# One block for three stages of a decoder layer, and self attention moved amid the context units

## What was changed

The three stages no longer open blocks. Each hands its engine programs to a `Stage`, and one block at the end runs them one after the other on each engine. What the ends of the blocks had ordered is now ordered by waits: VectorE waits for its last sum in stage one and in stage two, the first transfers of stage two wait for the first statistic of the layer norm, TensorE waits for the last projection ahead of stage three, and the big slots of stage one are numbered from the third. In the opening of stage two, the turned queries and keys, the self scores, their maximum, exponential, sum and normalisation of group 0 stand amid the context units; the weights of group 1 are split earlier; the root of the second context pass and its first norm too. The statistics of pass 1 are taken from PSUM, and VectorE's scaling of the cross output is a function of its own, which in the last group stands ahead of the row sums.

```diff
+class Stage:
+    def sync(self, run):
+        self.run_sync = run
...
-        big = lambda *use: order.append((use, sum(k < 3 for _, k in order) % 3))
+        big = lambda *use: order.append((use, (2 + sum(k < 3 for _, k in order)) % 3))
...
-        block = ctx.enter_context(nc.Block())
-        @block.sync
+        @part.sync
...
             outputs_added(STEPS - 1)
+            sl.wait_out(dve, "Wo", STEPS - 1)
...
-        for use in (("X", 0, 0), ("X", 0, 1), ("HT",), ("X", 0, 2), ("P", 0), ("XT", 0, 0), ("X", 1, 0), ("XT", 0, 1), ("X", 1, 1), ("QK", 0), ("X", 1, 2)):
+        for use in (("X", 0, 0), ("X", 0, 1), ("HT",), ("X", 0, 2), ("P", 0), ("XT", 0, 0), ("X", 1, 0), ("QK", 0), ("XT", 0, 1), ("X", 1, 1), ("X", 1, 2)):
             big(*use)
-        small("X", 0, 3), small("V", 0), small("X", 1, 3)
+        small("X", 0, 3), small("SS", 0), small("V", 0), small("X", 1, 3)
...
-            big("C", g, 0, 0), small("SS", g)
+            big("C", g, 0, 0)
+            if g:
+                small("SS", g)
...
         def _(sp):
+            sp.wait_ge(nm["stat_step"], 1)
             sp.dma_start(v0_raw[:], dram["w_first_value"]).then_inc(s["consts_in"], 16)
...
         def _(pool):
+            layernorm_root(pool, nm, LN_ABC, mv, rstd, const)
             pool.memset(ssq[:], 1.0).then_inc(s["memsets"], 1)
-            layernorm_root(pool, nm, LN_ABC, mv, rstd, const)
...
             first_value_weights()
+            pool.wait_ge(s["x_normed"], 2)
+            low_group(pool, wb, 1, "own")
+            self_normed(0)
             x_roots(1, 0)
-            low_group(pool, wb, 1, "own")
+            x_roots(1, 1)
             for g in range(GROUPS):
...
-                if g == 0:
-                    x_roots(1, 1)
                 if g:
+                    self_normed(g)
                     output_weights_low(g - 1)
...
             def inputs_copied(f):
                 sl.wait_full(act, "P", f)
                 ps = at("P", f)
+                if f == 1:
+                    act.wait_ge(s["qk_stat"], 3)
...
             high_group(act, wb, 1, "ctx")
+            sl.wait_full(act, "P", 0)
+            high_group(act, wb, 1, "own")
             x_turned(0, 0)
             x_drained(1, 0)
+            qk_turned(0)
             x_turned(0, 1)
+            self_exp(0)
             x_drained(1, 1)
-            qk_turned(0)
+            x_drained(1, 2)
             first_values_copied()
-            high_group(act, wb, 1, "own")
-            x_drained(1, 2)
             x_drained(1, 3)
...
             def inputs_stats(f):
-                dve.wait_ge(s["qk_copied"], f)
+                if f == 1:
+                    sl.wait_full(dve, "P", f)
+                    rows = [at("P", f)[:, 0, n * P:(n + 1) * P] for n in range(4)] + [qk_raw[:, 1, n] for n in range(4, 6)]
+                else:
+                    dve.wait_ge(s["qk_copied"], f)
+                    rows = [qk_raw[:, f % 2, n] for n in range(6)]
...
             x_normed(0, 1)
+            x_stats(1, 0)
+            self_max(0)
+            x_split(0, 1)
+            qk_split(0)
+            self_sum(0)
             round_fp8_halfway(dve, y_all[:, 1], e_all[:, 1], s["rounded_v"], 0)
             round_fp8_finish(dve, y_all[:, 1], e_all[:, 1], wide_all[:, 1], xq_all[:, 1], s["rounded_v"], 0)
-            x_stats(1, 0)
-            x_split(0, 1)
             x_stats(1, 1)
-            qk_split(0)
             own_tokens(1, x_res, picked, x_own[:, 0])
             x_stats(1, 2)
+            x_normed(1, 0)
             x_stats(1, 3)
             for g in range(GROUPS):
...
                 row_max_joined(g, 1)
+                if g:
+                    cross_scaled(g - 1)
                 if not more:
                     row_sums(g)
                 if g:
                     cross_quantised(g - 1)
+                if g == 0:
+                    inputs_stats(f)
                 if more:
                     row_sums(g)
...
             output_added(GROUPS - 1)
+            sl.wait_out(dve, "PJ", GROUPS - 1)
...
             x_projected(1, 0)
+            qk_turned(0)
             x_turned(0, 1)
+            self_scores(0)
             x_projected(1, 1)
-            qk_turned(0)
+            x_projected(1, 2)
             first_values()
-            x_projected(1, 2)
             x_projected(1, 3)
...
-                if g == 0:
-                    self_scores(g)
                 scores(g, 0, 0)
...
+            attended.wait_out(pe, "PJ", GROUPS - 1)
             for kd in range(KD):
...
+        block = ctx.enter_context(nc.Block())
+        @block.tensor
+        def _(pe):
+            one.run_tensor(pe)
+            two.run_tensor(pe)
+            last.run_tensor(pe)
```

More of the change, by code:

```diff
@@ L63, in flat, with gpsimd, scalar, vector @@
     return t.rearrange(f"p {names} -> p ({names})") if len(t.shape) > 2 else t
+class Stage:
+    def sync(self, run):
+        self.run_sync = run
+    def gpsimd(self, run):
+        self.run_gpsimd = run
+    def scalar(self, run):
+        self.run_scalar = run
+    def vector(self, run):
+        self.run_vector = run
+    def tensor(self, run):
+        self.run_tensor = run
 class Slots:
@@ L153, in fill_array, with attention_abc @@
         pe.matmul(out, ident[:], ident[:], start=True, stop=True)
-def attention_abc(nc, sem, x_res, c, wb, const, dram):
+def attention_abc(part, nc, sem, x_res, c, wb, const, dram):
     with ExitStack() as ctx:
@@ L255, in _ @@
                     load_group(sp, wb, dram, 1)
-        @block.gpsimd
+        @part.gpsimd
         def _(pool):
@@ L319, in _ @@
                 pool.tensor_tensor(rms[:, c4], ss[:, c4], neg_half[:, c4], ALU.pow).then_inc(s["rms_ready"], 1)
-        @block.scalar
+        @part.scalar
         def _(act):
@@ L404, in _ @@
                 act.activation(ogT[0][:, p].rearrange("p t h n -> p (t h n)"), at("oT", STEPS - 1)[:, p], ACT.Copy, scale=gw[:, 0:1]).then_inc(s["ogT_hi"], 1)
-        @block.vector
+        @part.vector
         def _(dve):
@@ L531, in _ @@
             outputs_added(STEPS - 1)
-        @block.tensor
+            sl.wait_out(dve, "Wo", STEPS - 1)
+        @part.tensor
         def _(pe):
@@ L744, in low_group, with attention_two @@
     pool.tensor_tensor(wb["w"][1][:, :, heads], wb["raw"][g % 2][:, :, heads], wb["w"][0][:, :, heads].bitcast(F32), ALU.subtract).then_inc(wb["split_" + part], 1)
-def attention_two(nc, sem, x_res, x_own, c, w_q, wmean, had, wb, const, nm, dram):
+def attention_two(part, nc, sem, x_res, x_own, c, w_q, wmean, had, wb, const, nm, dram):
     with ExitStack() as ctx:
@@ L907, in qk_centred @@
             def qk_centred(f):
+                if f == 1:
+                    pool.wait_ge(s["qk_copied"], f)
                 rows = qk_raw[:, f % 2]
@@ L931, in x_roots, with self_normed @@
                 pool.tensor_tensor(rx[:, t0:t1], ssq[:, t0:t1], neg_half[:, 0:t1 - t0], ALU.pow).then_inc(s["x_rms"], 1)
+            def self_normed(g):
+                pool.wait_ge(s["rsum_self"], g + 1)
+                pool.tensor_tensor(carrier[:], sms[:, 0:1], sms[:, 0:1], ALU.mult)
+                for n in range(HPG):
+                    last = pool.tensor_scalar(probs_s[:, n], probs_s[:, n], sms[:, n:n + 1], 1.0, ALU.mult, ALU.mult)
+                last.then_inc(s["norm_self"], 1)
             def output_weights_low(g):
@@ L1145, in _ @@
                     ternary_clipped(FF_WEIGHTS - 1)
-                self_exp(g)
+                if g:
+                    self_exp(g)
                 cross_exp(g, 0)
@@ L1246, in inputs_stats @@
             def inputs_stats(f):
-                dve.wait_ge(s["qk_copied"], f)
+                if f == 1:
+                    sl.wait_full(dve, "P", f)
[3 more added lines that the diff above has]
+                    rows = [qk_raw[:, f % 2, n] for n in range(6)]
                 for n in range(6):
-                    last = dve.bn_stats(qk_stats[:, n], qk_raw[:, f % 2, n])
+                    last = dve.bn_stats(qk_stats[:, n], rows[n])
                 last.then_inc(s["qk_stat"], 1)
@@ L1293, in self_halfway, with cross_scaled @@
                 round_fp8_halfway(dve, ys[:], es[:], s["rounded_s"], 5 * g)
-            def cross_quantised(g):
+            def cross_scaled(g):
                 sl.wait_full(dve, "OX", g)
@@ L1302, in cross_quantised @@
                 sl.release(last, "OX", g)
+            def cross_quantised(g):
                 sl.wait_out(dve, "OX", g)
@@ L1374, in _ @@
                 f, more, project = g + 1, g + 1 < GROUPS, 0 < g < GROUPS - 1
-                self_max(g)
+                if g:
+                    self_max(g)
                 row_max(g, 0, 0)
@@ L1378, in _ @@
                 row_max_joined(g, 0)
-                self_sum(g)
+                if g:
+                    self_sum(g)
                 row_max(g, 1, 0)
                 if g == 0:
-                    x_normed(1, 0)
                     x_normed(1, 1)
@@ L1393, in _ @@
```

(39 more changed lines are left out.)

## The program it belongs to

```python
x = _layernorm(x + _L0_attn_ref(x, ...))             # gated linear attention with slots, 16 heads, causal
x = _layernorm(x + _L0_xattn_ref(x, ctx_2048, ...))  # stage two, below
x = _layernorm(x + _L0_ffn_ref(x, ...))              # Hadamard-rotated ternary feed-forward

# stage two: 8 groups of 2 query heads; inputs layer-normed and rounded to fp8 per kind
q, qx    = fp8_linear(ln(x), wq), fp8_linear(ln(x), wqx)    # each head normed
k, v     = fp8_linear(ln(x), wk), fp8_linear(ln(x), wv)     # self attention, 256 keys
kx, vx   = ctx @ w_kv_x.T                                    # cross attention, 1601 keys, kx normed
out      = fp8_linear(concat(softmax(q k) v, softmax(qx kx) vx), wproj)
```

## The kernel as it stood

| | before |
|---|---|
| median of 3 runs (lowest, highest) | 418.28 us (417.37, 418.99) |
| the profiled execution: its time, the span of its slowest core | 417.26 us, 415.5 us |
| spans of the eight cores | 409.9 to 415.5 us |
| mean granted TensorE clock, the two dies | 0.980, 0.987 |
| TensorE busy | 373.3 us (90%) |
| VectorE busy | 268.4 us (65%) |
| ScalarE busy | 250.4 us (60%) |
| GpSimd busy | 226.7 us (55%) |
| stage two starts, stage three starts | 124.4 us, 390.3 us |

### One profiled run, no edit

The page is one execution under the profiler, slowest core; times in us unless marked ns, Lnnn a source line. Parts: engine busy times, 40 slices in busy tenths (PEclk is TensorE's granted clock), DMA queues, the critical chain, the costliest instruction groups (busy, mean ns, idle before and its releaser), DMA issues. The chain is left out here.

```text
span 415.5 us, 6902 instructions; the slowest of 8 cores (409.9 to 415.5 us)
## 1 busy us (share of the span) xinstructions
PE 373.3 (90%) x2594; PEld 346.5 (83%) x2594; DVE 268.4 (65%) x587; ACT 250.4 (60%) x449; POOL 226.7 (55%) x213
## 2 busy tenths in 40 slices
PE   1998899999778777789999999999999999997894
PEld 1988788998678676689999999999989999987773
DVE  2175767778567877667657757668568466563554
ACT  3436355363315536677687787696897887676132
POOL 2444839677425425677756656567577575552130
PEclk9999999999899889998999999999999999999998
DMA  7740470701004022002402403301041201001000
GB/s 201 247 162 0 129 275 8 254 1 52 0 2 168 2 101 91 11 2 84 170 1 81 174 0 116 139 2 53 21 183 50 98 31 53 2 5 47 0 2 13
DMA packets 7520, 31.47 MB, mean 76 GB/s; under 512 B 2112, under 2 KB 2368, under 8 KB 5184
## 3 DMA queue, kind: packets, MB, share of 16 engines
q1 hardware_dynamic: 7488, 31.04, 21.6%
HBM read 30.90 MB, written 0.13 MB: 75 GB/s over the span
## 5 line engine op out<-in xcount | busy, mean ns | idle before, releaser
L139 PE MATMUL b_slot<-wb_hi,ctx_features_hi 128*128 128x256 f32 (+1 forms) x208 | 62.8, 302 | 1.0 <-PEq L162 1.0
L140 PE MATMUL b_slot<-wb_lo,ctx_features_hi 128*128 128x256 f32 (+1 forms) x208 | 59.5, 286 | 0.0
L141 PE MATMUL b_slot<-wb_hi,ctx_features_lo 128*128 128x256 f32 (+1 forms) x208 | 59.2, 284 | 0.0
L1562 PE MATMUL b_slot<-pT,vx 128*128 128x256 f32 (+1 forms) x208 | 50.1, 379 | 0.0
L744 POOL TENSOR_TENSOR wb_lo<-wb_raw,wb_hi 128x512 fp32r<-128x512 f32 (+1 forms) x16 | 39.3, 2462 | 16.5 <-ACT wb_hi L738 8.0
L931 POOL TENSOR_TENSOR rx<-ssq,neg_half 128x8 f32<-128x8 f32 (+1 forms) x16 | 23.5, 1471 | 36.3 <-DVE ssq L1200 36.3
L1562 PEld LDWEIGHTS b_slot<-pT,vx 128*128 128x128 f32 (+1 forms) x208 | 38.1, 190 | 3.8
L1274 DVE TENSOR_REDUCE mxp<-b_slot 128x1 f32<-128x800 f32 (+1 forms) x32 | 31.0, 986 | 15.6 <-PE b_slot L141 15.5
L139 PEld LDWEIGHTS b_slot<-wb_hi,ctx_features_hi 128*128 128x128 f32 (+1 forms) x208 | 39.5, 190 | 1.5 <-issue 1.2
L1074 ACT ACTIVATE probs_cross<-b_slot,mxx 128x800 f32<-128x800 f32 (+1 forms) x32 | 29.4, 925 | 18.1 <-DVE mxx L1278 17.7
L140 PEld LDWEIGHTS b_slot<-wb_lo,ctx_features_hi 128*128 128x128 f32 (+1 forms) x208 | 39.3, 189 | 0.6
(11 more groups left out here) (319 smaller groups left out, 1147.9 us busy)
## 6 DMA issues: line engine op xcount, KB each, us to landing
wb_raw<-dram_w_group SPq DMA_DIRECT2D x8, 1024.0 KB, 9.1
vg_raw<-dram_abc_vg SPq DMA_DIRECT2D x4, 1024.0 KB, 7.4
wp_raw<-dram_w_proj SPq DMA_DIRECT2D x8, 512.0 KB, 4.3
sqk_raw<-dram_abc_sqk SPq DMA_DIRECT2D x3, 768.0 KB, 6.0
wo_raw<-dram_abc_wo SPq DMA_DIRECT2D x4, 512.0 KB, 4.9
ff_raw<-dram_w_gate SPq DMA_DIRECT2D x2, 1024.0 KB, 6.9
ff_raw<-dram_w_up SPq DMA_DIRECT2D x2, 1024.0 KB, 7.1
ff_raw<-dram_w_down SPq DMA_DIRECT2D x2, 1024.0 KB, 6.7
```

Source lines behind the costliest of these rows:

```text
L139: pe.matmul(out, lh, rh, start=first, stop=False, **kw)
L140: pe.matmul(out, lh, rl, start=False, stop=False, **kw)
L141: return pe.matmul(out, ll, rh, start=False, stop=last, **kw)
L1562: last = pe.matmul(at("OX", g)[:, 0, 0:2 * P], vx[g % 2][0:r, t], pT[m % 2][0:r, i], start=t == 0, stop=t == CT - 1)
```

## Forecast, written ahead of the run

TensorE was taken to bound the whole (373.3 of 415.5 us busy), with the change acting on its waits in the opening of stage two. The terms 0.3 + 0.3 + 3.0 + 0.8 = 4.4 us gave 413.9 us, range 410.5 to 417.0.

## On the chip

The kernel now needs 1.5% less time.

The changed kernel takes 412.34 us (median of 4 runs, 411.03 to 412.83) against 418.55 us before (median of 4, 417.37 to 418.99): ratio 0.9851, 95% interval 0.9819 to 0.9883, so about 6.2 us faster. The profiled execution took 412.6 us, its slowest core 410.9 us; the cores lie between 407.4 and 410.9 us, and the dies' clocks are 0.984 and 0.984.

A forecast was written before the change was run, and what follows sets the result against it.

The forecast's parts named there:

- 0.3 us from the first boundary: End of stage one: TensorE stands 1.05 us; as VectorE waits for the small constants, only 0.3 us was counted as won.
- 0.3 us from the second boundary: Second block end: TensorE stands 0.84 us, about 0.5 us of it VectorE's last sum, which stays; 0.3 us counted as won.
- Both waits go: 3.0 us: Opening of stage two: self attention between the context units removes waits of 1.48 us (PSUM bank) and 1.52 us (GpSimd).
- 0.8 us more: Opening of stage two: six turns of queries and keys move into the 2.66 us wait for the keys' second half.
- Half clock was counted as nothing: Stretch after the 2.66 us wait, partly at half clock (0.79 granted over 147 to 155): nothing counted as won.
- The way to a slower end that was named: Opening of stage two: ScalarE's weight copy and VectorE's self maximum delay the key chain, 1.7 us more half clock: about 420.2 us.

## Afterwards

### Why the time and the range were right, and several steps were not

The main cause of the 6.2 us is the new order in and after the opening of stage two. It takes 4.4 us of TensorE's idle time away; about 1.6 us more, by an estimate, is less time at a lowered clock on the slowest core ((1 - granted clock) times its span was 6.9 us instead of 8.5 in the mean of the runs). The new order alone, with the three blocks kept, took 411.68 us against 418.38; one block alone, with the old order, took 418.19, and made TensorE's stretches 0.4 us longer. With self attention of group 0 and the norms and statistics of pass 1 put back into the loop over the groups, and all else kept, the kernel took 416.38 us.

The prediction gave 413.9 us, within 410.5 to 417.0; measured were 412.34. Its sum was 4.4 us, and from the last product of stage one to the first turns of stage three TensorE did take 4.4 us less, read on cores at full clock. That the two sums agree is luck, for terms were too big and others missing:

- **"0.3 us from the first boundary", as the constants hold VectorE.** The first boundary lost 0.67 us on every core: TensorE started its context units at once, and then waited 3.10 us for the normed rows instead of 1.13. The step missed a wait that the change itself makes: the change put GpSimd's memset behind its first root, and that made VectorE wait 0.86 us for it. With only that wait moved behind the layer norm's rows, the normed rows came 0.95 us earlier, 0.28 us ahead of the kernel before. The constants are the next limit, on some cores only. Where they had landed, TensorE's inputs came 0.95 us earlier too, on five cores; on the three others VectorE waited 0.92 to 1.21 us for them, and only 0.1 to 0.4 us was left. In the kernel before, they delayed the inputs by 0.1 to 0.3 us on four of eight cores.
- **"0.3 us from the second boundary."** Right: 0.25 us with one block alone. A term of 0.43 us was missing there, from the cross output scaled ahead of the row sums in the last group.
- **"Both waits go: 3.0 us", for self attention done early.** Mis-sized: putting self attention of group 0 back, and with it one root of the second context pass, cost 1.74 us in the stretches at full clock. The single PSUM bank that had held the self scores back for 1.48 us now holds the last context unit back for 1.10 us, behind the copied values of self attention; and context scores now wait 0.79 us for ScalarE's exponential.
- **"0.8 us more", for the turns of queries and keys.** They did move into the wait ahead of the second half of the keys, and that wait's end did not move (8.88 us after the inputs of all tokens in both). But the six turns had taken TensorE only 0.57 us from the first to the instruction behind them. And with self attention and the moves for pass 1 put back and these turns left early, the stretch behind was only 0.15 us shorter than before (10.76 instead of 10.91): the waits in it grew from 1.49 to 1.61 us, and the rest of its work took longer. With the 3.0 us above, 3.8 us were counted from the second half of the keys to the inputs of pass 1; 1.8 us came there.
- **Group 0 was left out of the sum, and it gave the most.** From the inputs of pass 1 to those of pass 2 TensorE took 20.96 us instead of 23.53. Before, it stood there four times, 3.25 us together, for ScalarE, VectorE and GpSimd. With the norms and statistics of pass 1 moved back into the loop the stretch took 22.67 us; with self attention moved back 21.07; with both 23.53, as before, and the kernel 416.38 us. So either move alone saves part of the same waits, and the two together are worth 4.2 us of the 4.4 over all stretches.
- **Half clock was counted as nothing.** It was worth about 1.6 us at the end, by the estimate above. Which core has which stretch at half clock differs from core to core and from one kernel to the next. Each of the two moves undone alone cost 1.7 us in the stretches and yet ended at 412.5 and 412.4 us: (1 - granted clock) times the span of their slowest cores was 5.9 and 5.2 us instead of 6.9, which makes up for most of it. By the Trainium skill, "TensorE: Matmul & The Clock Gate", section Terms, throttled time costs its length times one minus the clock's ratio, so half of it at half clock. The traces agree where TensorE sets the pace: 1.7 us by that rule lengthened the stretch before stage three by 1.66 us, and the stretch behind the keys by 1.6. They don't where it waits for others: the 8.17 us to the inputs of all tokens stayed 8.17 at a granted clock of 0.79. Why one order has less half clock isn't settled; no run changed the clock alone.
- The way to a slower end that was named, the key chain held up by the copy of the weights, did not come: the second half of the keys came 8.88 us after the inputs of all tokens, as before. Its sum, 418.3 + 1.7, also makes 420.0 us and not 420.2.

### What to carry to other kernels

Taking a barrier away starts the next engine earlier, but the time is won only if the chain behind it starts earlier as well; look at what its first consumer waits for next, and look on all cores, for a wait for a transfer can be there on some and not on others. Work moved early pays in the stretch that it leaves: add up the waits there too, not only the wait in front of the moved instruction. Where the clock blurs the times, compare stretches between the same marks on cores at full clock, and let a pair of moves be undone together before calling either useless.

### What the runs showed of the hardware beside this

The last of the eight small transfers at the start of stage two, 1 KB of constants, took 1.7 to 4.5 us from issue to landing, issued in the same order in all kernels. The spread is within each kernel: 1.7 to 4.3 us over the eight cores before, 1.8 to 4.5 us after. A stretch of passes 2 to 7 took 149.14 to 149.21 us on every core with full clock in all kernels, while times of whole kernels spread by 0.4%.
